# Cross-attention scores: one 64-row key stack per head on either half of the array

**Profile.** One profiled execution on the slowest core, in us unless ns is written; L12 is line 12 of the kernel. 1 busy time (PEld: TensorE's weight loads), 2 busy tenths in 40 slices (PEclk: granted clock), 3 DMA queues, 4 the chain that ended last, 5 costly groups with the idle time before them and its releaser, 6 DMA issues. The chain is left out here.

```text
span 2565.0 us, 54637 instructions
## 1 busy us (share of the span) xinstructions
PE 2154.0 (84%) x20379; PEld 1431.0 (56%) x20395; DVE 1657.7 (65%) x3658; ACT 1353.3 (53%) x1604; POOL 1439.2 (56%) x746
## 2 busy tenths in 40 slices
PE   4799998999999998899989998998735766579997
PEld 1355565555555565555555555555324554468885
DVE  5577767767677777677776777773575553644443
ACT  2266655666656766577666666666123343123332
POOL 2166665666666676577666666666127774024442
PEclk9698888888888999899899899996878776679998
DMA  3434344434344344434343334521103333347775
GB/s 115 102 85 104 85 99 120 99 85 104 85 102 130 89 100 105 122 90 104 97 130 90 96 93 102 131 50 35 32 34 136 126 122 123 110 152 216 226 236 138
DMA packets 161667, 282.11 MB, mean 110 GB/s; under 512 B 58259, under 2 KB 127891, under 8 KB 161427
## 3 DMA queue, kind: packets, MB, share of 16 engines
q1 hardware_dynamic: 152626, 266.85, 37.3%
q0 software_dynamic: 8832, 12.06, 2.4%
HBM read 159.49 MB, written 29.88 MB: 74 GB/s over the span
## 5 line engine op out<-in xcount | busy, mean ns | idle before, releaser
L330 POOL TENSOR_TENSOR pl<-pT,ph 128x1024 f16<-128x1024 f32 x416 | 881.6, 2129 | 605.6 <-ACT ph L563 605.6
L448 DVE CUSTOM_DVE_ANT_0 junk<-ring,mbias 128x804 bf16<-128x804 f32 x512 | 507.1, 990 | 280.7 <-issue 271.3
L561 ACT ACTIVATE pT<-score,lift 128x1024 f32<-128x1024 f32 (+1 forms) x416 | 464.4, 1116 | 280.7 <-PE score L666 186.4
L563 ACT ACTIVATE ph<-score,lift 128x1024 f16<-128x1024 f32 (+1 forms) x416 | 463.8, 1115 | 0.0
L618 PE MATMUL ring<-cp,wkp 128*128 128x402 f16 x1536 | 345.0, 371 | 41.8 <-DVE v L407 31.7
L644 PE MATMUL ring<-kh,qh 32*128 32x402 f16 x1024 | 285.5, 361 | 67.3 <-DVE v L407 33.0
L629 PE MATMUL ring<-wvp,cp 128*128 128x256 f16 (+1 forms) x2496 | 333.5, 292 | 3.5 <-DVE mx L448 1.1
L550 ACT ACTIVATE kh<-ring,bks 128x402 f16<-128x402 f32 x256 | 147.9, 606 | 351.5 <-PE ring L618 351.5
L666 PEld LDWEIGHTS score<-qst,kst 96*128 96x128 f16 (+1 forms) x3328 | 241.5, 105 | 112.9 <-issue 26.8
L629 PEld LDWEIGHTS ring<-wvp,cp 128*128 128x128 f16 (+1 forms) x2496 | 249.7, 105 | 93.4 <-issue 46.8
L662 PE MATMUL score<-qaug,kaug 72*128 72x512 bf16 (+1 forms) x832 | 272.8, 412 | 6.0 <-DVE qaug L463 4.1
(11 more groups left out here) (222 smaller groups left out, 2945.3 us busy)
## 6 DMA issues: line engine op xcount, KB each, us to landing
cx<-in_ctxT SPq DMA_DIRECT2D x32, 1601.0 KB, 7.6
w1p<-wsp SPq DMA_DIRECT2D x23, 1408.0 KB
kst<-kh SPq DMA_DIRECT2D x256, 100.5 KB, 2.2
msk<-in_mask SPq DMA_DIRECT2D x64, 400.2 KB, 8.0
kst<-kh SPq DMA_DIRECT2D x256, 99.6 KB, 2.2
w2p<-wsp SPq DMA_DIRECT2D x23, 640.0 KB
kst<-kl SPq DMA_DIRECT2D x128, 100.5 KB, 2.2
kst<-kl SPq DMA_DIRECT2D x128, 99.6 KB, 2.3
```

Source lines behind the costliest of these rows:

```text
L330: pool.tensor_tensor(pl[:, u].rearrange("p h q -> p (h q)"), pT[:, u], ph[:, u].rearrange("p h q -> p (h q)"), ALU.subtract).then_inc(pl_r ...
L448: dve.tensor_tensor_reduce(junk[:, n % 2], ring[:, 0:2, 0:KW], mbias[:, 2 * KW * half:2 * KW * half + 2 * KW].rearrange("p (c k) -> p c k" ...
L561: act.activation(pT[0:n, u], scored, ACT.Exp, bias=lift[0:n, 0:1], scale=SSCALE)
L563: act.activation(ph[0:n, u].rearrange("p h q -> p (h q)"), scored, ACT.Exp, bias=lift[0:n, 0:1], scale=SSCALE).then_inc(exp_done, 1)
```

**Old kernel.**

- time, median of 3: 2547.16 us
- span of the profiled execution: 2565.0 us
- its mean granted TensorE clock: 0.874
- TensorE busy (matmuls): 2154.0 us, 84%
- VectorE busy: 1657.7 us, 65%
- GpSimd busy: 1439.2 us, 56%
- ScalarE busy: 1353.3 us, 53%
- DMA, mean: 110 GB/s

**Task.**

```python
def _L0_xattn_ref(q, k, v, attention_mask, Wq, bq, Wk, bk, Wv, bv):
    ...
    qp = (q @ Wq.T + bq).reshape(b, t_q, h, d // h).transpose(0, 2, 1, 3)
    kp = (k @ Wk.T + bk).reshape(b, t_kv, h, d // h).transpose(0, 2, 1, 3)
    vp = (v @ Wv.T + bv).reshape(b, t_kv, h, d // h).transpose(0, 2, 1, 3)
    scores = jnp.einsum('bhqd,bhkd->bhqk', qp, kp) / jnp.sqrt(jnp.float32(d))
    mask = (attention_mask == 1)[:, None, :, :]
    scores = jnp.where(mask, -jnp.inf, scores)
    attn = jax.nn.softmax(scores, axis=-1)
    out = jnp.einsum('bhqk,bhkd->bhqd', attn, vp)
...
x = x + _L0_xattn_ref(_layernorm(x, axis=-1), ctx_1024, ctx_1024, mask_BxSxS2_ik1, ...)
x = x + _L0_attn_ref(_layernorm(x, axis=-1), ...)
x = x + _L0_ffn_ref(_layernorm(x, axis=-1), ...)
```

**Change tried.** Score stacks are laid out per head on 64 rows: row 4i + z holds high keys, high keys and low keys (z = 0, 1, 2) of the 32 head dimensions of a pair, and z = 3 a constant 32768 against which the query side carries the negated maximum divided by 32768. The query stack has heads of one parity on rows 0 to 63 and of the other on rows 64 to 127, with no zeros in its columns. Each score tile is then two mask matmuls of 64 rows and 512 columns, on different row halves and PSUM banks, and sixteen matmuls of 64 rows and 64 columns, alternating between the halves. The key stack has two buffers instead of one. The mask needs no copy into another tile, since its own tile (two buffers) is used as weights. The turned maxima, spread by VectorE over 32 rows, are written into row 3 of each four of the query stack by a DMA. The blocked queries for the maxima are made once for all batches in the lead-in, stored to DRAM and loaded per batch, as are the queries of the stack; VectorE's per-batch step QB is gone. ScalarE writes its exponentials through a reordered view. The maxima matmuls stay on 32 rows.

```diff
-STACK = 3 * STRIP
+HALF = P // 2
+SHIFT = 32768.0
...
-            kst = sb1("kst", [STACK, PAIRS, NK], F16)
+            kst = sb1("kst", [P, 2, PAIRS, NK], F16)
...
-            qst = sb1("qst", [STACK, 2, PAIRS, 2 * S], F16)
+            qm = sb1("qm", [P, 2, DC, 2 * S], F16)
+            qst = sb1("qst", [P, 2, PAIRS, S], F16)
+            turned = sb1("turned", [STRIP, PAIRS, S], F16)
...
+                    def load_block_queries(b, j):
+
+                        after(sp, m_done, MUNITS * (b - 1))
+                        sp.dma_start(qm[:, j].rearrange("p t q -> p (t q)"),
+                                     qm_d[:, bass.ds(b, 1)].rearrange("p o f -> p (o f)")).then_inc(qm_in, 16)
+
+                    def stack_queries(b, j):
+
                         after(sp, st_done, KT * (b - 1))
...
-                        sp.dma_start(kaug[0:64, j], mbias[0:64, 0:NK]).then_inc(kaug_in[j], 16)
...
+                        for z, part in enumerate((0, 1, 0)):
+                            sp.dma_start(qst[z:P:4, j], q_d[part, :, bass.ds(b * S, S)].rearrange("(h i) q -> i h q", i=STRIP)).then_inc(qst_in[j], 16)
...
-                        after(sp, st_done, KT * b + (KSPLIT + 1 - KT if part == 0 else 0))
+                        after(sp, st_done, KT * (b - 1))
                         for r in range(4):
                             for z, src in enumerate((kh, kh, kl)):
-                                sp.dma_start(kst[STRIP * z:STRIP * z + STRIP].rearrange("p (t r) k -> p t r k", t=DC)[:, :, r, cols],
-                                             src[STRIP * r:STRIP * r + STRIP, :, cols]).then_inc(stacked[part], 16)
+                                sp.dma_start(kst[z:P:4, j].rearrange("i (t r) k -> i t r k", t=DC)[:, :, r, cols],
+                                             src[STRIP * r:STRIP * r + STRIP, :, cols]).then_inc(stacked[j][part], 16)
+
+                    def shift_queries(b, j):
+
+                        sp.wait_ge(turned_ready, b + 1)
+                        sp.dma_start(qst[3:P:4, j], turned[:]).then_inc(shift_in, 16)
...
                     def spread_shift(b):
 
                         dve.wait_ge(mt_done, b + 1)
-                        rows = slice(64, 64 + PAIRS)
-                        dve.tensor_tensor(qaug[rows], mt_ps.unsqueeze(1).to_broadcast([PAIRS, PAIRS, P]),
-                                          sel_m[rows].unsqueeze(2).to_broadcast([PAIRS, PAIRS, P]),
-                                          ALU.mult).then_inc(qaug_ready, 1)
+                        after(dve, shift_in, b * 16)
+                        dve.tensor_tensor(turned[:], mt_ps.unsqueeze(1).to_broadcast([STRIP, PAIRS, S]),
+                                          sel_m[:].unsqueeze(2).to_broadcast([STRIP, PAIRS, S]),
+                                          ALU.mult).then_inc(turned_ready, 1)
...
-                        scored = score[0:n, 2 * slot:2 * slot + 2].rearrange("p s k -> p (s k)")
-                        act.activation(pT[0:n, u], scored, ACT.Exp, bias=lift[0:n, 0:1], scale=SSCALE)
...
+                        scored = score[0:n, 2 * slot:2 * slot + 2].rearrange("k a (h q) -> k a h q", q=S)
+                        act.activation(pT[0:n, u].rearrange("k (h a q) -> k a h q", a=2, q=S), scored, ACT.Exp, bias=lift[0:n, 0:1], scale=SSCALE)
...
                         if kt == 0:
-                            pe.wait_ge(qaug_ready, b + 1)
-                            pe.wait_ge(kaug_in[j], i * 16 + 16)
-                            pe.wait_ge(qst_in[j], i * (16 * 12) + 16 * 12)
-                            pe.wait_ge(stacked[0], b * (16 * 12) + 16 * 12)
+                            pe.wait_ge(mask_ready, b + 1)
+                            pe.wait_ge(qst_in[j], i * 48 + 48)
+                            pe.wait_ge(shift_in, b * 16 + 16)
+                            pe.wait_ge(rows_in, 32)
+                            pe.wait_ge(stacked[j][0], i * (16 * 12) + 16 * 12)
...
-                        for s in range(2):
-                            pe.matmul(score[0:n, 2 * slot + s, :], kaug[:, j, rows],
-                                      qaug[:, 4 * s:4 * s + 4, :].rearrange("p a q -> p (a q)"), start=True, stop=False,
+                        sides = [slice(HALF * side, HALF * side + HALF) for side in range(2)]
+                        for side, part in enumerate(sides):
+                            pe.matmul(score[0:n, 2 * slot + side, :], mbias[part, j, rows], delta[part, :], start=True, stop=False,
                                       skip_group_check=True)
                         for p in range(PAIRS):
-                            mm = pe.matmul(score[0:n, 2 * slot + p // 4, P * (p % 4):P * (p % 4) + P], kst[:, p, rows], qst[:, j, p, :],
-                                           start=False, stop=True, skip_group_check=True)
+                            for side, part in enumerate(sides):
+                                mm = pe.matmul(score[0:n, 2 * slot + side, S * p:S * p + S], kst[part, j, p, rows], qst[part, j, p, :],
+                                               start=False, stop=True, skip_group_check=True)
                         mm.then_inc(st_done, 1)
```

More of the change, by code:

```diff
@@ L41 @@
 BIG = float(2.0 ** 100)
-LEAST = -1e29
+LEAST = -2e9
 EPS = 1e-5
@@ L51 @@
 STRIP = 2 * DH
-STACK = 3 * STRIP
+HALF = P // 2
+SHIFT = 32768.0
+QPB = CH // S
 ST = 256
@@ L140, in program @@
         wsp = nc.dram_tensor("wsp", (E, PIECES, P, 2, WP), F16).ap()
+        q_d = nc.dram_tensor("q_d", (2, D, TOK), F16).ap()
+        qm_d = nc.dram_tensor("qm_d", (P, B, DC * 2 * S), F16).ap()
         xn_stored, acc_stored = sem("xn_stored"), sem("acc_stored")
@@ L180, in program @@
             bv = sb1("bv", [P, D])
-            sel_q = sb1("sel_q", [P, 2, S], F16)
-            sel_m = sb1("sel_m", [64 + PAIRS, PAIRS])
-            qh_all, ql_all = sb1("qh_all", [P, DC, TOK], F16), sb1("ql_all", [P, DC, TOK], F16)
+            sel_q = sb1("sel_q", [P, 2])
+            sel_m = sb1("sel_m", [STRIP, PAIRS])
+            fold = sb1("fold", [P, S])
             cx = sb1("cx", [P, DC, NKP])
@@ L207, in program @@
             m8 = sb1("m8", [P, PAIRS])
-            negm = sb1("negm", [P, PAIRS])
+            negm = sb1("negm", [P, STRIP])
             rs = sb1("rs", [P, PAIRS])
@@ L213, in program @@
             xw = pT[:, 0:2].rearrange("p s (c k) -> p s c k", c=DC)
+            lead = kst[:, 1].rearrange("p h k -> p (h k)")
+            qh_all = lead[:, 0:DC * TOK].rearrange("p (t n) -> p t n", t=DC)
+            ql_all = lead[:, DC * TOK:2 * DC * TOK].rearrange("p (t n) -> p t n", t=DC)
+            qblk = lead[:, 2 * DC * TOK:2 * DC * TOK + DC * 2 * CH].rearrange("p (b t g q) -> p b t g q", t=DC, g=2, q=S)
             ctx_in, ch_ready, cl_ready = sem("ctx_in"), sem("context_high_ready"), sem("context_low_ready")
             wp_high, wp_ready = sem("weights_high_parts"), sem("weight_parts_ready")
-            mask_in, mask_ready, kaug_in = sem("mask_in"), sem("mask_ready"), [sem(f"kaug_in{j}") for j in range(2)]
+            mask_in, mask_ready = sem("mask_in"), sem("mask_ready")
+            blocks_ready, qm_first, qm_rest, q_out = sem("block_queries_ready"), sem("qm_first_out"), sem("qm_rest_out"), sem("queries_out")
+            rows_in, qm_in, shift_in = sem("shift_rows_in"), sem("block_queries_in"), sem("shift_in")
             q_done, qh_kept, q_kept = sem("q_done"), sem("qh_kept"), sem("q_kept")
@@ L220, in program @@
             k_done, kh_kept, k_kept = sem("k_done"), sem("kh_kept"), sem("k_kept")
-            stacked = [sem(f"keys_stacked{j}") for j in range(2)]
-            qb_ready, qst_in = sem("block_queries_ready"), [sem(f"queries_stacked{j}") for j in range(2)]
+            stacked = [[sem(f"keys{j}_stacked{part}") for part in range(2)] for j in range(2)]
+            qst_in = [sem(f"queries_stacked{j}") for j in range(2)]
             v_done, vh_kept, v_kept = sem("v_done"), sem("vh_kept"), sem("v_kept")
@@ L234, in program @@
             CONSTS = [(ident[:], a["ident"]), (sel_q[:], a["sel_q"]),
[L235 to L236 removed]
+                      (sel_m[:], a["sel_m2"]), (fold[:], a["fold"]),
+                      (delta[:], a["delta"]),
                       (wq[:], a["xWqT"]), (wk[:], a["xWkT"]), (wv[:], a["xWvT"]),
@@ L266, in _, with store_queries, load @@
                         sp.dma_start(dst, src).then_inc(consts_in, 16)
-                    def load(b):
+                    def store_queries(n):
+                        sp.wait_ge(blocks_ready, 2 * (n + 1))
+                        sp.dma_start(qm_d[:, n * QPB:n * QPB + QPB], qblk.rearrange("p b t g q -> p b (t g q)")).then_inc(qm_first if n == 0 else qm_rest, 16)
+                    def load(b, j):
                         after(sp, cl_ready, KC * b)
@@ L292, in stack_keys @@
+                    def stack_keys(b, j, part):
                         cols = slice(0, 2 * KW) if part == 0 else slice(2 * KW, NK)
```

(69 more changed lines are left out.)

45 lines of the change are left out of this document (16 added, 29 removed).

**Estimate beforehand.** In attention TensorE's own time, less waits on VectorE, was taken as the bound. 92 - 10 - 34 - 20 - 15 saved some 13 us, up to 60 us more with overlap; likeliest between, 2515 us, range 2430 to 2610.

**Effect.** New time over old: 0.9707, so faster.

The changed kernel took 2480.56 us (median of 5, 2470.31 to 2486.11) where the kernel before took 2547.94 us in the same session: 0.9707 of its time, 95% interval 0.9667 to 0.9746, 67 us less between the medians and 75 us less by the ratio. The forecast was 2515 us, 32 us less. The profiled execution took 2470.31 us, the fastest of the five, with a span of 2468.5 us and a mean granted TensorE clock of 0.891. The profiled execution of the kernel before has a span of 2565.0 us and is slower than its median, so the two traces lie 96 us apart and not 67.

The account below looks back on a forecast made before the run.

Parts of the forecast that it names:

- TensorE's own time counts: Attention part, first two thirds of the span: TensorE is busy nearly always, so its time counts, less waits on VectorE.
- The forecast's sum: Whole kernel: 92 - 10 - 34 - 20 - 15, some 13 us saved.
- Masks side by side: Two 512-column mask matmuls per key tile: if they run side by side, 0.22 us goes, 92 us over 416 tiles.
- Sixteen narrow matmuls no quicker than seventeen small value matmuls: Sixteen 64-column matmuls per key tile: about 0.03 us each, 0.45 to 0.5 us together, 10 us more at worst likely.
- side case: Small matmuls of each key tile: if those of the two halves overlap as well, up to 60 us more saved.
- Borders between tile heights: Where half-height tiles meet full-height work: about 0.1 us each, some 11 new ones a batch, 34 us lost.
- The maxima by DMA: First score tile about 1.6 us later, 50 us in all; over half vanishes in the att wait, 20 us stay.
- Gain lost between maxima: Between maxima, where the VectorE reduction paces TensorE: perhaps 15 us of the gain is lost.

**Why the prediction was wrong: it left out VectorE's step.**

**The main cause.** The change takes a VectorE step out of every batch (two products that lay the batch's queries out in blocks) and makes TensorE's score tiles shorter, and the measured gain of 67 to 75 us needs both. With the step alone put back into the changed kernel it took 2586.3 us, 1.6% more than the kernel before; with the score tile's matmuls put in sequence by halves, so that a tile took 0.90 us again, it took 2600.79 us, 1.8% more than before; and the step alone taken from the kernel before gave 2531.04 us, 0.8% less. One gain alone does not do because the change also has a price. Between 800 and 1600 us, where the mean granted clock of the two traces was 0.94 and 0.93, a batch gained 1.9 us in the section that held the step and 2.6 us in the sections with the first six score tiles; it lost 2.2 us between TensorE's turning of the maxima and the first score tile, where TensorE waits for what VectorE does behind its scaling of the maxima, and 0.3 us more between the fifth and the fourteenth maximum. The sum is 2.0 us a batch, 63 us in 32 batches.

**The step that failed: what the change takes from VectorE and adds to it had no term.** The forecast said that TensorE's own time counts where the change acts, less waits, and put no price on the two products of 128 x 256 that the change drops from VectorE. One of them took 1.82 us, since it began just after a GpSimd instruction and ended 0.15 us behind it, and the maxima and the value copies behind it in VectorE's order held up TensorE. The section of the period with the step got 2.0 us shorter, 64 us in 32 batches, twice the whole forecast gain of 32 us. Put back, the step cost 115 us in the changed kernel, while two instructions of 0.27 us without inputs at the same place, about as long as the products without their wait, cost 18 us, within noise. So it was the wait for GpSimd that counted.

**Luck.** The forecast's sum was 13 us saved, with up to 60 us more if the narrow matmuls of the two halves overlap. They did overlap, and 73 us is close to the measured 67 us, but by errors that cancel: the dropped step gave some 60 us that the sum lacked, the later start of the first score tile cost some 70 us where the sum had 20, and waits between the maxima 62 us where it had 15.

**Masks side by side, 92 us of TensorE's time: the size was right.** Two masks went from 0.442 to 0.226 us a tile (medians), 90 us over 416 tiles. The Trainium skill ("TensorEngine Tiling (Array Packing)", Key Properties) says that tiles of the array run weight loads and matmuls in parallel; this trace agrees.

**Sixteen narrow matmuls no quicker than seventeen small value matmuls, 10 us lost: wrong.** The 0.03 us of a small matmul was taken for a limit of the whole queue. Neighbours on one half of the rows did keep to it (0.029 us from start to start), but alternating between the halves sixteen took 0.232 us between two score tiles where eight had taken 0.449 us: 90 us gained in 416 tiles. With the masks that is 180 us of TensorE's time before the borders, where the forecast had 82 us, and up to 60 us more in its side case. But this error alone does not decide the outcome: with the narrow ones half by half (0.687 us a tile) the kernel took 2496.48 us, 16 us more and within noise, though that order gave back only 0.13 us of the 0.22 us a tile.

**Borders between tile heights, 0.1 us each: about right.** From the start of a full-height key projection of six matmuls to a score tile behind it the time went from 1.031 to 1.126 us, and from values to a score tile from 0.469 to 0.552 us; behind a tile the border took 0.097 us (0.329 against 0.232 us for the sixteen).

**The maxima by DMA, 20 us for a later first score tile: the place was right, the main cause was not.** The stretch from turning the maxima to the first score tile grew by 2.15 us a batch, some 70 us. The DMA came last in every second period only, and cost 0.45 us of idle time there, some 7 us in all; in the others it had landed 2.2 us before the tile began. VectorE held the rest up: scaling the maxima became two instructions of 8 elements a row, which took 2.5 us a batch, all but some 0.3 us of it a wait for GpSimd, and TensorE then waited for the value copies behind them. With reductions in their place the stretch was 4.26 us instead of 6.21 us and the kernel took 2448.67 us, 30 us less; there the DMA cost 1.22 us in every second period. The wait for VectorE's att, in which the forecast hid over half of this price, vanished altogether, but not because of the later start: with the stretch at 4.26 us it stayed away.

**Gain lost between maxima, 15 us: too small.** Five of the thirteen score tiles lie between the fifth and the fourteenth maximum, where each maximum waits for VectorE's reduction of the one before. That section took 16.54 us before and 16.72 us after, although its five tiles got 1.94 us shorter (three of them lie before a maximum and lost 0.424 us each, two before values 0.335 us). TensorE's idle time there rose from 0.34 to 2.14 us a batch: 62 us of its saving in 32 batches became waiting.

**The clock had no term either.** The mean granted clock from 200 to 1600 us was 0.91 in the profiled execution before and 0.94 in the changed one, and 0.89 both with the step back and with the score tiles in sequence. But from 800 to 1600 us it was 0.94 and 0.93, and there a batch was 1.97 us shorter all the same, so the gain between the medians does not need a higher mean clock. The low stretches moved inside the period. In the kernel before TensorE waited some 2.1 us for att in nearly every second period, and in the section behind it, from the first to the fifth maximum, the granted clock of those periods was 0.71 and the section took 10.84 us; in the other periods, with no such wait, it was 1.00 and 7.84 us. In the changed kernel it was 1.00 and 7.13 us. Taking the step from the kernel before left the att wait in place: the section with the step shrank by 2.16 us, while this one grew by 1.12 us, at a clock of 0.56 in every second period. In the changed kernel the low clock stands between the turning and the first score tile instead (0.68, before 0.92).

**Open.** VectorE's product att, which scales the output of a finished batch, lost its own wait for GpSimd in every variant of the changed kernel (1.27 to 0.29 us each, two a batch), and TensorE's 31.4 us of waiting for it went with that, as did the low clock behind it. No run put that back, so its share of the gain is not separated from that of the shorter tiles; in the profiled execution before, the wait was some 1.1 us a batch and the lower clock behind it 1.5 us. With the step back, or with the tiles in sequence, att is as short as in the changed kernel and the kernel is still slower than before, so it is not enough by itself. No run put back the single buffer of the key stack or the copy of the mask either; they too stand changed in both of those kernels.

**What to carry to other kernels.**

Before pricing a change by the engine that is busiest, list every instruction that it drops or adds on the others, with the duration in the trace and not what its size suggests: two products of one shape at 1.82 and 0.28 us tell of a wait. Where engines hand buffers to each other in fixed orders, split the period at fixed points and add up gains and losses section by section; here two gains and one loss of 1.9 to 2.6 us a batch made most of the sum, and one section hardly moved. Compare such sections at the same granted clock, and every kind of period for itself. In this kernel small VectorE instructions on SBUF operands were best put where GpSimd is idle, or in a form that did not wait for it, as the reduction in place of the scaling.

**What the runs showed of the hardware that was not expected.**

- Matmuls of 64 rows and 64 columns, each with its own weights, alternate between two row halves at 0.232 us for sixteen, 14.5 ns each; neighbours on one half start 29 ns apart, the small full-height ones 28 ns.
- A matmul on one half can start before matmuls ahead of it in the queue that use the other half: a mask started after five of the eight in front of it, in 227 of 233 tiles.
- VectorE instructions of 8 elements a row took up to 2.08 us when GpSimd was at work, against 0.16 us at least; all the long ones ended 0.02 to 0.03 us behind a GpSimd instruction; a reduction of the same data took 0.17 us for all rows and setting memory 0.272 us each time. The Trainium skill ("SBUF — State Buffer", Who interferes with whom) says that a reduction never contends with GpSimd on this chip; the runs agree.
